# Unread products on TensorE during the arithmetic of two BatchNorms in a graph-network kernel

## The chip, the cores and the metric

The kernel runs as one program on all 8 cores of one Trainium2 chip, four on each of its two dies. Each core computes 4 of the 32 batch elements of the result; the first two layers are needed over the whole batch, for the statistics of a BatchNorm, and every core computes them in full. No core waits for another. The metric is the device time of the slowest core in microseconds (us), median over runs.

## The reference

Four residual graph layers on x (32 batch elements, 256 nodes, 128 features), each followed by a LayerNorm:

```python
x = _layernorm(x + _L0_gnn_ref(x, adj, ...))   # Laplacian product, 4-head attention, MLP
x = _layernorm(x + _L1_gnn_ref(x, adj, ...))   # normalised adjacency, MLP with two BatchNorms
x = _layernorm(x + _L2_gnn_ref(x, adj, ...))   # masked attention with refinement
x = _layernorm(x + _L3_gnn_ref(x, adj, ...))   # two graph convolutions, LSTMs over windows
```

The change lies in the second of them:

```python
agg = jnp.einsum('nm,bmd->bnd', A_hat, features)
x = agg.reshape(-1, d)
h = jax.nn.relu(_batchnorm(x @ W1.T + b1, g1, be1))     # 256 hidden features
out = h @ W2.T + b2
out = _batchnorm(out, g2, be2)                          # 128 features
```

A `_batchnorm` takes mean and variance over all 32 x 256 rows, so nothing after it can start before the last row ahead of it is there.

## The kernel before, in words

Everything is float32, laid out by hand for five engines with semaphores; each engine has one instruction stream in a fixed order.

**Stage A** (to about 526 us). For each of the 32 batch elements, the first layer and the first product of the second. The order of steps on each engine is a table written by hand (`ORDER_A`, `FIRST`), run by `bodies` (L1030 for TensorE). The last steps on TensorE are `agg` (L1012, two calls with the normalised adjacency, into `Hb`, which is PSUM bank 7; ScalarE copies it to `aggT`) and `l1` (L1017, two calls of 256 columns, weights `V1`, line of the instruction L1021). ScalarE copies each result of `l1` into `Hall` (L730), and VectorE takes statistics of every second one (`bnH`, L1404).

**First BatchNorm.** VectorE aggregates the statistics (L1428, L1430), GpSimd takes the inverse root (`root`, L516 and L517, after the wait in L598), VectorE makes scale and shift (`scale_shift`, L1414 to L1419), and ScalarE waits for these in L739. TensorE has nothing to do.

**The second product.** The hidden features are treated in NCH = 16 chunks of 512 columns. For each chunk ScalarE applies scale, shift and ReLU (`aff`, L745, two instructions), TensorE multiplies by `V2` (`mm2`, L1033, two calls that accumulate, L1038, into banks 0 and 1 in turn), and VectorE takes statistics (`ev`, L1442; for the first two chunks it also keeps this core's own rows, L1440). TensorE's part is:

```python
def mm2(c, par):
    pt.wait_ge(B_["aff"], c + 1)
    wait(pt, B_["ev"], c - 1)
    for k in range(HC):
        mm = pt.matmul(bank[par][:], V2[:, k, :], ..., start=(k == 0), stop=(k == HC - 1))
```

**Second BatchNorm.** The same with one column: L1447 and L1448 on VectorE, L516 and L517 on GpSimd, L1414 to L1421 on VectorE. Again TensorE has nothing to do.

**Stage C** (from about 567 us). The third and fourth layer for this core's 4 batch elements, ordered by a planner of due times (`by_clock`). It opens with `z` on ScalarE (L753, scale and shift, one instruction for each element) and `zt` on TensorE (L1046, turns them back, instructions at L1049, banks 4 to 7), then sums, statistics and a LayerNorm on VectorE (L1455, L1265, L1268, L1274), `yt` on TensorE (instructions at L901), and the query and key products (L1058, L1059), the first dense work of the stage.

A call `pt.matmul` in float32 appears in the trace as two MATMULs, each with a LDWEIGHTS of its own.

Of the kernel before, what the change touches and what calls it, by code (L numbers as in the profile page):

```python
# [17 lines left out]
B = 32  # L18
CORES = 8
OWN = B // CORES  # L20
N = 256
# [91 lines left out]
def wait(eng, s, v):  # L113

    if v > 0:
        eng.wait_ge(s, v)
# [66 lines left out]
def build(nc, t, out):  # L183

    with ExitStack() as ctx:
        def sb(name, shape, dt=F32, scope=ctx):
            return scope.enter_context(nc.sbuf_tensor(name, shape, dt))
# [4 lines left out]
        def sems(prefix, names):  # L192
            return {k: sem(f"{prefix}_{k}") for k in names}
# [4 lines left out]
        A_T = sb("A_T", [P, J, N])  # L198
# [4 lines left out]
        ident = sb("ident", [P, P])  # L203
# [123 lines left out]
        bank = [ctx.enter_context(nc.psum_tensor(f"bank{i}", [P, 512], F32)) for i in range(8)]  # L327
# [28 lines left out]
        act = sems("act", ["x1t", "hi", "v", "R", "x2t", "gelu", "agg", "l1"])  # L356
# [20 lines left out]

        UNITS = [(p, st) for p in range(1, SKIP + 1) for st in range(p)]
        NU, NF = len(UNITS), sum(st > 0 for _, st in UNITS)

        def later_steps(u):
            return sum(st > 0 for _, st in UNITS[:u])
# [425 lines left out]
        def _(pt):  # L808
# [57 lines left out]
            for k in range(SQUARINGS):  # L866
# [10 lines left out]
                for m in range(J):  # L877
                    bk = (Sb, Pb)[k % 2][m]
                    for c in range(J):
                        mm = pt.matmul(bk[:, 0:N], src[:, c, m * P:(m + 1) * P], src[:, c, :],  # L880
                                       start=(c == 0), stop=(c == J - 1))
# [151 lines left out]
# [5 lines that stand above are left out]
                    mm = pt.matmul(bank[par][:], V2[:, k, :], H[k].rearrange("p (c n) -> p c n", c=NCH)[:, c, :],  # L1038
                                   start=(k == 0), stop=(k == HC - 1))
                mm.then_inc(pe["l1"], 1)  # L1040

            for c in range(NCH):
                mm2(c, c % 2)


            def zt(b):  # L1046
# [526 lines left out]
```

## Time and profile before

| what | us |
|---|---|
| time before, median of 3 runs | 678.61 (676.87 to 683.0) |
| the profiled execution, its own time | 678.71 |
| its span, slowest core (core 0) | 676.9 |
| outside the span (678.71 less 676.9) | 1.8 |
| spans of the eight cores | 672.0 to 676.9 |

The span is the time from the first to the last instruction of a core. TensorE's granted clock is given as a share of full speed, 1.00 for 2.4 GHz and 0.50 for 1.2 GHz; a figure between these is the mean of a stretch with both. The time of a record of TensorE includes the latency of its end, so the pace of a series is read from the starts of its groups. The profile page shows the slowest core.

### The profile page before, as it was taken

Reading aid. Unit: us, or ns where it says so; the run is one execution under the profiler, and the core shown is the slowest. Engines: PE = TensorE matmul, PEld = TensorE weight load, DVE = VectorE, ACT = ScalarE, POOL = GpSimd, SP = SyncE. Lnnn points to the kernel's source line nnn. Section 1 sums busy time; section 2 is a strip of 40 time slices with the busy share of each in tenths; the row PEclk is TensorE's granted clock in tenths of the full one; section 3 lists DMA queues with packets and bytes.
Section 4 is the critical chain, followed back from the end, with each engine's and each line's share of the span. In section 5 each row is a group of like instructions: output and inputs, shape, how many; then the busy total and the mean of one; then the engine's idle time right before and its main releaser. Section 6 shows DMA issues by size and latency. Waiting matters only on the chain.

```text
span 676.9 us, 13356 instructions; the slowest of 8 cores (672.0 to 676.9 us)
## 1 busy us (share of the span) xinstructions
PE 554.3 (82%) x3542; PEld 442.4 (65%) x3542; DVE 485.7 (72%) x1815; ACT 449.0 (66%) x1211; POOL 321.8 (48%) x577
## 2 busy tenths in 40 slices
PE   4999887798888888888887888898855595989993
PEld 3899786566666666666676776676643242776883
DVE  4423438989899999999999999988865346573435
ACT  1443368878878878878878878888742671617552
POOL 1212533676775776676676766665564003130001
PEclk9999899989999999999999999999999697889987
DMA  8910123232322331322322422421100000000001
GB/s 195 324 35 1 47 62 97 61 90 59 73 76 59 87 79 45 98 63 61 99 63 58 100 63 55 100 57 47 45 0 2 0 0 0 1 1 0 1 1 31
DMA packets 38330, 39.57 MB, mean 58 GB/s; under 512 B 6768, under 2 KB 33136, under 8 KB 37616
## 3 DMA queue, kind: packets, MB, share of 16 engines
q1 hardware_dynamic: 38256, 38.72, 22.3%
q8 instruction: 30, 0.49, 0.3%
q14 instruction: 44, 0.36, 0.2%
HBM read 13.00 MB, written 0.52 MB: 20 GB/s over the span
## 4 chain that ended last, share of the span: by engine, by line
DVE 30%; PE 27%; ACT 17%; issue 14%; POOL 11%; DVEq 1%; POOLq 0%; ACTq 0%
PE bank L1119 6%; PE bank L1038 5%; ACT Ex L681 4%; DVE bn L1265 4%; PE bank L880 4%; POOL rs L517 4%; DVE bank L1331 4%; DVE n L1379 3%; DVE u L1389 3%; PE bank L849 3%; ACT L719 2%; ACT L716 2%; DVE bnH L1404 2%; ACT hT L716 2%; PE bank L909 2%
## 5 line engine op out<-in xcount | busy, mean ns | idle before, releaser
L681 ACT ACTIVATE Ex<-bank,nmax 128x256 f32<-128x256 f32 x256 | 119.8, 480 | 24.8 <-DVE nmax L1331 24.2
L1331 DVE CUSTOM_DVE_ANT_0 bank<-bank,MaskBias 128x256 f32<-128x256 f32 x256 | 102.3, 441 | 11.1 <-PE bank L944 10.1
L693 ACT ACTIVATE PTs<-bank 128x512 f32<-128x512 f32 x128 | 75.9, 606 | 19.1 <-PE bank L956 18.2
L956 PE MATMUL bank<-ident,Ex 128*128 128x128 f32 x512 | 72.7, 274 | 6.3 <-ACT Ex L681 2.7
L517 POOL TENSOR_TENSOR rs<-ve,nhalf 128x2 f32<-128x2 f32 x104 | 73.4, 706 | 8.2
L944 PE MATMUL bank<-Stack 96*128 96x256 f32 x256 | 65.8, 338 | 5.2 <-ACT Ex L681 3.6
L956 PEld LDWEIGHTS bank<-ident,Ex 128*128 128x128 f32 x512 | 58.6, 141 | 11.4 <-ACT Ex L681 9.8
L681 ACT ACTIVATION_READ_ACCUMULATOR Ex<-bank,nmax 128x1 f32 x256 | 53.9, 210 | 0.0
L516 POOL TENSOR_TENSOR ve<-mv,eps 128x2 f32<-128x2 f32 x104 | 20.5, 197 | 67.0 <-DVE mv L1268 66.1
L944 PEld LDWEIGHTS bank<-Stack 96*128 96x128 f32 x256 | 41.6, 190 | 13.1 <-issue 10.9
L1265 DVE BATCH_NORM_STATS2 bn<-u 128x6 f32<-128x128 f32 x192 | 46.7, 285 | 2.8
L504 POOL TENSOR_TENSOR Hall<-rows,Yt 128x512 f32<-128x512 f32 x16 | 20.8, 1300 | 58.0 <-ACT Yt L631 58.0
L909 PE MATMUL bank<-AhT,Xn 128*128 128x256 f32 x128 | 38.2, 424 | 8.7 <-POOL Xn L586 7.4
L1119 PE MATMUL bank<-Hall,Wih 128*128 128x128 f32 (+3 forms) x144 | 38.1, 416 | 2.8 <-DVE Hall L1517 2.7
L1379 DVE SCALAR_TENSOR_TENSOR n<-u,mv,rows 128x128 f32<-128x128 f32 x64 | 35.7, 597 | 6.2 <-POOL rs L517 6.1
L998 PE MATMUL bank<-x2T,W1g 128*128 128x256 f32 x128 | 34.5, 392 | 4.6 <-ACT x2T L707 4.6
L1274 DVE TENSOR_SCALAR n<-u,mv,rs 128x128 f32<-128x128 f32 x64 | 29.8, 505 | 9.6 <-POOL rs L517 9.5
L909 PEld LDWEIGHTS bank<-AhT,Xn 128*128 128x128 f32 x128 | 23.0, 200 | 20.9 <-POOL Xn L586 14.2
L1038 PE MATMUL bank<-Hall,weights 128*128 128x512 f32 x64 | 30.8, 646 | 7.0 <-ACT Hall L745 7.0
L1008 PE MATMUL bank<-weights,hT 128*128 128x128 f32 x256 | 35.3, 283 | 1.1 <-ACT hT L716 1.1
L1331 DVE DVE_READ_ACCUMULATOR2_ANT nmax<- 128x1 f32 x256 | 35.7, 139 | 0.0
L527 POOL TENSOR_TENSOR rs<-ve,nhalf 128x2 f32<-128x2 f32 x32 | 26.5, 829 | 18.6 <-DVE ve L1290 18.6
(235 smaller groups left out, 1444.7 us busy)
## 6 DMA issues: line engine op xcount, KB each, us to landing
Stack<-QK SPq DMA_DIRECT2D x384, 64.0 KB, 2.0
Xring<-in_x SPq DMA_DIRECT2D x16, 256.0 KB, 3.2
Hall<-in_xT SPq DMA_DIRECT2D x1, 2048.0 KB, 22.5
weights<-in_weights SPq DMA_DIRECT2D x1, 1152.0 KB, 13.5
Hall<-in_xT SPq DMA_DIRECT2D x1, 1024.0 KB, 16.2
Wih<-in_L_gnn_WihT SPq DMA_DIRECT2D x1, 1024.0 KB, 24.9
Whh<-in_L_gnn_WhhT SPq DMA_DIRECT2D x1, 1024.0 KB, 27.2
Hall<-in_xT SPq DMA_DIRECT2D x1, 768.0 KB, 10.3
```

The costliest lines, as they stand in the source:

```text
L517: return g.tensor_tensor(out_, tmp, nhalf[:, 0:n_], ALU.pow)
L681: e = a.activation(Ex[h % 2][:, j, :], Sb[h % 2][:, j * N:(j + 1) * N], ACT.Exp, scale=-1.0, bias=nmax[:, h, j:j + 1], accum_out=rsum[par] ...
L693: a.activation(PTs[par][:, :, h, :], Pb[h % 2][:].rearrange("p (k n) -> p k n", k=J), ACT.Copy)\
L909: mm = pt.matmul(bk[:, 0:N], lhs[:, c, :], rhs[:, c, :], start=(c == 0), stop=(c == J - 1))
L944: mm = pt.matmul(Sb[h % 2][:, j * N:(j + 1) * N], Stack[par][0:COPIES * HD, h, 0, j * P:(j + 1) * P], Stack[par][0:COPIES * HD, h, 1, :], ...
L956: mm = pt.transpose(Pb[h % 2][:, k * N + j * P:k * N + (j + 1) * P], Ex[h % 2][:, j, k * P:(k + 1) * P], ident[:])
L1008: mm = pt.matmul(Wb[par][:, j * P:(j + 1) * P], hT[par][:, c, j * P:(j + 1) * P], W2[:, c, :], start=(c == 0), stop=(c == HC - 1))
L1038: mm = pt.matmul(bank[par][:], V2[:, k, :], H[k].rearrange("p (c n) -> p c n", c=NCH)[:, c, :], start=(k == 0), stop=(k == HC - 1))
L1119: return pt.matmul(shaped(bank[4 * s + gi], p), wt[:, p - 1, gi, :], rhs, start=start, stop=stop)
L1265: chain(d.bn_stats(bn[k][:, j, :], u[:, j, :]))
L1331: e = d.tensor_tensor_reduce(o, o, MaskBias[:, j, :], -1.0, LARGEST, ALU.add, ALU.min, nmax[:, h, j:j + 1])
L1379: e = d.scalar_tensor_tensor(n3[:, j, :], u3[par][:, j, :], mv[2][:, j, 0:1], row["L0_gnn_g3"][:], ALU.subtract, ALU.mult)
```

## The change

TensorE's stream gets a wait and 14 products between the last step of stage A and the first chunk of the second product, and 8 more products behind the last chunk. Each is one call of 256 columns: the identity is the stationary operand, the first half of the transposed adjacency `A_T` moves, and the result goes into bank 7, where nothing reads it. The wait is for ScalarE's last copy out of bank 7 in stage A (`act["agg"]` at 32). The next to write bank 7 is `zt` of the fourth element, later in the same stream.

```diff
+            def keep_going(times):
+
+                for _ in range(times):
+                    pt.matmul(bank[7][:, 0:N], ident[:], A_T[:, 0, :], start=True, stop=True)
+
+            pt.wait_ge(act["agg"], B)
+            keep_going(14)
             for c in range(NCH):
                 mm2(c, c % 2)
+            keep_going(8)
```

## Rows read from the trace of the kernel before

**Rows 1.** The page: TensorE's busy time, and its granted clock in 40 slices
```profile
PE 554.3 (82%) x3542; PEld 442.4 (65%) x3542; DVE 485.7 (72%) x1815; ACT 449.0 (66%) x1211; POOL 321.8 (48%) x577
...
PEclk9999899989999999999999999999999697889987
```

**Rows 2.** The view of the cores: span and mean granted clock
```profile
core 0: 676.9 us, clock 0.961
...
core 3: 676.3 us, clock 0.954
...
die 0 (median of its cores): 676.2 us, clock 0.956
die 1 (median of its cores): 672.9 us, clock 0.963
```

**Rows 3.** The chain that ended last, core 0, around both BatchNorms: start, us, what
```profile
524.40 1.78 PE bank L1021 x4
...
533.20 30.86 PE bank L1038 x64
...
567.11 0.61 ACT Hall L753
...
567.76 0.70 PE bank L1049 x2
```

**Rows 4.** Stretches of core 0: start:end, length, TensorE busy, granted clock, DMA
```profile
522.40:525.70 3.30, 2.83 (x7) 0.50 0.00 0
525.80:529.10 3.30, 0.36 (x2) 1.00 0.00 0
529.20:533.20 4.00, 0.00 (x1) 0.50 0.00 0
533.20:539.30 6.10, 6.10 (x7) 0.50 0.00 0
539.40:564.00 24.60, 24.60 (x58) 1.00 0.00 0
564.10:566.60 2.50, 0.00 (x0) 1.00 0.00 0
566.75:567.75 1.00, 0.00 (x0) 0.50 0.00 0
```

**Rows 5.** The timeline of core 0: start, us, engine, instructions
```profile
499.66 1.03 PE L1021 MATMUL bank<-aggT,weights 128*128 128x256 f32 x4
500.53 1.03 PE L998 MATMUL bank<-x2T,W1g 128*128 128x256 f32 x4
...
531.63 22.65 ACT L745 ACTIVATE Hall<-Hall,shH,scH 128x512 f32<-128x512 f32 x32 [4.83 <-DVE shH L1419]
...
573.59 1.20 PE L901 MATMUL bank<-ident,y 128*128 128x128 f32 x4 [3.66 <-DVE y L1274]
...
577.15 1.06 PE L1058 MATMUL bank<-Hall,weights 128*128 128x256 f32 x2
...
578.00 1.06 PE L1059 MATMUL bank<-Hall,weights 128*128 128x256 f32 x2
```

**Rows 6.** Stretches of core 3 and of core 4, TensorE, same columns as rows 4
```profile
core 3: us, PE busy (x), PEclk, DMA share, GB/s
...
525.00:530.00 5.00, 2.07 (x4) 0.50 0.00 0
530.00:540.00 10.00, 5.89 (x9) 0.57 0.00 0
...
core 4: us, PE busy (x), PEclk, DMA share, GB/s
530.00:540.00 10.00, 8.56 (x17) 0.78 0.00 0
```

**Rows 7.** The timeline of core 3 around the second BatchNorm
```profile
567.81 2.17 PE L1049 MATMUL bank<-ident,Hall 128*128 128x128 f32 x8 [3.72 <-ACT Hall L753]
573.39 1.20 PE L901 MATMUL bank<-ident,y 128*128 128x128 f32 x4 [3.42 <-DVE y L1274]
```

## The prediction

> **What bounds the kernel now.** I began with the page. TensorE is busy 82% of the span, more than any other engine, and its granted clock stands at 9 or above in all slices up to the 31st; below 8 it is in the 32nd and 34th (about 524 to 541 and 558 to 575 us) and in the last, at the output [rows 1]. The first two are the two BatchNorms. The view of the cores shows that the slowest core sets the time: core 0 with 676.9 us, core 3 close behind with 676.3, while die 1 has a median of 672.9 [rows 2]. A saving on core 0 alone is therefore worth at most 0.6 us.
>
> The chain that ended last shows what is on the path of core 0 here [rows 3]. The last product of stage A starts at 524.40 and ends at 526.18. The arithmetic of the first BatchNorm follows, and the second product starts at 533.20: 7.02 us in which TensorE has nothing. Then all of the 64 records of L1038 are on the chain, 30.86 us to 564.06. The second BatchNorm takes from there to the first turning at 567.76, 3.70 us without work for TensorE.
>
> The stretches of core 0 show the price [rows 4]. The clock was 0.50 in 522.40 to 525.70, after an idle stretch, came back to 1.00 with the work of that stretch, and fell to 0.50 at about 529.15, 3.0 us after the last product. It was still 0.50 when the second product began, and stayed there for 6.1 us of unbroken work. From 539.4 to 564.0 it was 1.00. After the second product it held 1.00 for 2.5 us of idleness and was 0.50 at 566.75.
>
> **Part 1, the 14 products.** What they cost in time of TensorE. L1021 and L998 are the same shape, 256 columns, two calls and four records: their starts are 0.87 us apart at full clock, so a record takes 0.2175 us and a call 0.435 us; at the lower clock L1058 and L1059 are 0.85 us apart for two records, 0.425 us each, 0.85 us a call [rows 5]. 14 calls are 28 records: 6.09 us at full clock, 11.9 us at half. The idle stretch is 7.02 us [rows 3]. The wait ahead of them costs nothing: it is for a copy by ScalarE that the last `l1` has needed already. Nothing is queued behind it but the products. Neither VectorE, ScalarE nor GpSimd waits for them, so the arithmetic of the BatchNorm stays as long as it is; the extra instructions bring no DMA of data. Bank 7 is read by nobody at that time.
>
> Core 0, where the clock is 1.00 at 526.18: the products end at 526.18 + 6.09 = 532.3, 0.9 us before the second product is due. The clock then falls neither at 529.15, as TensorE was working, nor in an idle stretch of 0.9 us, since before it held for 2.5 us and more of idleness [rows 4]. The second product begins at full clock. What was done in 6.15 us at half takes 3.08 us: **minus 3.1 us**. Does another engine then set the pace? ScalarE applies ReLU in 22.65 / 32 = 0.708 us an instruction, 1.42 us a chunk [rows 5]; TensorE at full clock needs four records of 512 columns, twice the columns of L1021, 4 x 0.43 = 1.7 us. TensorE stays the bound, and the full 3.1 us come through.
>
> Core 3: the clock was 0.50 through all of 525 to 530 and its mean in 530 to 540 was 0.57 [rows 6]. Its second product started at 540 less 5.89 = 534.1 (work is unbroken from there), and the low part of 530 to 540 is 20 x 0.43 = 8.6 us, to 538.6. So 4.5 us of its work ran at half, worth 2.25 us. Its products start at the low clock, at 534.1 less 7.0 = 527.1. Its last two steps keep it at work from about 525, but for half a microsecond, so the clock rises during the products, not after them. On core 0 it rose 3.3 us and more after work began at 522.06, and 6.15 us after 533.20: between these lies the rise here. I take 4 us after 525, at 529: 1.9 us at half are 4.5 records, the other 23.5 take 5.1 us, end at 534.1, in time. With 6.15 us it rises at 531.2: 9.6 records at half, 18.4 at full, end 535.2, which is 1.1 us late, and the gain is 1.15. So core 3 gains **2.25, between 1.15 and 2.25**. Core 4 as an example of die 1: start 540 less 8.56 = 531.4, low until 530 + 20 x 0.22 = 534.4, 3.0 us, worth 1.5. The other five lie between these and core 0. Die 1 is 3 us ahead as it is [rows 2].
>
> One rule of the Trainium skill speaks against filling. The row first: on core 0 dense products of 512 columns ran for 24.6 us at a granted clock of 1.00 while the other cores ran the same program [rows 4]. "TensorE: Matmul & The Clock Gate", the section on the clock gate, says that a die on which three or more cores run dense matmuls is limited to 13/16 of the clock after 5 to 20 us. By the row, 6 us more of it change nothing; by the rule, an estimate from the page's figure, 24.6 us of work would take 3/13 longer, 5.7 us. The sum goes by the row.
>
> **Part 2, the 8 products.** They begin at full clock, after the second product: 16 x 0.2175 = 3.5 us, against 3.70 us to the first turning [rows 3]. They end 0.2 us before it is due and delay nothing. What do they give? The clock would stay 1.00 into `zt`. Core 3 already shows this case: its clock was still high in most of `zt`, and its eight turnings took 2.17 us; from the first of them to the first of `yt` it took 573.39 less 567.81 = 5.58 us [rows 7], where core 0, at half clock, took 573.59 less 567.76 = 5.83 [rows 3, 5]. So **0.25 us** on core 0 and nothing on core 3. Behind `zt` TensorE is idle for 3.4 to 3.7 us [rows 5, 7] and has little to do after that, so the clock falls then, later than before, and the query and key products start at half clock as now. Bounds: 0 and 0.5 us. At half clock the eight would take 6.8 us, 3.1 more than the gap; but half clock needs a fall within the second product, and 24.6 us at 1.00 show none.
>
> **What moves by luck.** Query and key products started at half clock at about 576.9 and two pairs are at 0.85 us [rows 5]. When the clock rises in them depends on where it is caught: stage C comes 2 to 3 us earlier, and the rise may fall earlier or up to some 3 us later against the work, worth minus 1.7 to plus 1.5 us on a core. Over eight cores the slowest takes rather the bad side: plus 0.4.
>
> **The sum.** Core 0: 676.9 - 3.1 - 0.25 = 673.6. Core 3: 676.3 - 2.25 = 674.05, now the slowest. With 0.4 for the luck 674.45, and 1.8 around the span gives 676.25; I say **676.2**. The profiled execution took 678.71, the median of the runs 678.61, so no correction is needed: 2.4 us faster, 0.4%. A measurement of this kernel tells about 1% from no change, and this is within it.
>
> **The rivals.**
> A, *unread products don't hold the clock*. The change then does not do what it says. For it: no stretch of the trace shows products of the identity alone. Against it: L1021, of the same shape, brought the clock back in 522.4 to 525.7. Price: core 0 does 13.5 records at full until 529.15, 14.5 at half take 6.2 us, end 535.3, 2.1 us late; those 2.1 us at half would have given half as much at full, so 1.05 us later in the end. Core 3 starts at half: 11.9 us, end 539.0, 4.9 us late, and its clock rises only after that: 676.3 + 4.9 = 681.2, with 1.8 some **683.0**, slower. It decides from 7.0 / 28 = 0.25 us a record upwards. The Trainium skill, in the same page's part on PE-mode transposes, says that transposes don't count as busy for the clock; the products here are ordinary ones with the identity, and no row tells whether they fall under it. 8%.
> B, *late rise*. Products that start at half on several cores overrun (core 3: 1.1 us late), and query and key products fall on the bad side (1.5): core 3 at 676.3 - 1.15 + 1.5 = 676.65, time 678.5, no change. For it: eight cores, and one is enough. Against: it asks for both at once on a core that was slow already. 14%.
> C, *stage C stays warm*. The clock holds over the gap behind `zt`, and the query and key products run at full: 3.4 us at half become 1.7. Core 3: 674.05 - 1.7 = 672.3, time **674.2**; on both sides of luck down to 672.5. Against it: clocks fell in gaps of 3.0 us. 6%.
> D, *a lower clock under load*, the mechanism of the rule above: if the products tipped the following 24.6 us to the lower level throughout, 24.6 us more, 703. 2%.
> The forecast, both parts as worked out, 70%, with 674.5 to 677.8 as its own range.
>
> **How the numbers follow.** The range reaches down to C's better end, 672.5, and up through B to between B and A, 680.0: A's 683.0 and D stay outside. Faster by over 1% would be under 671.8: 3%. Slower by over 1% would be above 685.4: D and the far end of A, 3%. Within 1%: 94%.
>
> **What would show it.** In the trace after: 28 records more between L1021 and L1038, starts 0.2175 us apart on core 0; L1038 beginning 7.0 us after the last L1021 on all cores, or up to 1.1 us later where the clock was low; granted clock 1.00 from its first record; L1038 in 27.7 us in place of 30.86; 16 records behind it that end before L1049; `zt` to `yt` in 5.6 us on every core; the query and key products still in part at half. Wrong would be: a clock of 0.50 at the start of L1038 (A), L1038 more than 8 us after L1021 (B), 0.2175 us records in L1058 from the first (C), L1038 at neither pace (D).

## The result, and the profile after

The kernel with the change takes 676.77 us, median of 22 runs, against 679.34 us for the kernel before, also 22 runs, taken beside them. The ratio is 0.9966 with a 95% interval of 0.9951 to 0.9981: 0.34% faster, 2.3 us, clear of noise and within the 1% of the forecast. Forecast were 2.4 us. Medians are over all runs; in a few of them one die is at a lower granted clock and 2 to 6% slower, and ratios, intervals and the means over cores below leave these out. The profiled execution took 676.69 us with a span of 674.9.

The page of the kernel after, the lines that answer to [rows 1]:

```profile
PE 566.2 (84%) x3586; PEld 453.6 (67%) x3586; DVE 487.0 (72%) x1815; ACT 448.6 (66%) x1211; POOL 320.2 (47%) x577
...
PEclk9999999988999999989999999999988898889987
```

TensorE is busy for 11.9 us more and the kernel is faster: 44 records more, 28 and 16, as expected. (The page before is that of core 0, this one of core 4.) The digits below 8 in the 32nd and 34th slice are gone; what is left of them is an 8. In the view of the cores, beside [rows 2]:

```profile
core 3: 670.1 us, clock 0.968
core 4: 674.9 us, clock 0.962
...
die 0 (median of its cores): 671.0 us, clock 0.969
die 1 (median of its cores): 671.8 us, clock 0.968
```

The 3.3 us by which die 0 was behind die 1 before are gone, but that is not shown to be the work of the change: over 27 runs of the kernel before, taken with the experiments on one chip, die 0 less die 1 lay anywhere between -4.3 and 3.6 us. The slowest core is now one of die 1. Its timeline on TensorE, core 4 (L1045 are the unread products, L1057 is `zt`, L1066 and L1067 are the query and key products):

```profile
524.81 2.07 PE L1021 MATMUL bank<-aggT,weights 128*128 128x256 f32 x4 [0.47 <-ACT aggT L725]
526.68 6.74 PE L1045 MATMUL bank<-A_T,ident 128*128 128x256 f32 x28
533.91 27.80 PE L1038 MATMUL bank<-Hall,weights 128*128 128x512 f32 x64 [0.49 <-ACT Hall L745]
561.55 3.62 PE L1045 MATMUL bank<-A_T,ident 128*128 128x256 f32 x16
565.43 1.91 PE L1057 MATMUL bank<-ident,Hall 128*128 128x128 f32 x8 [0.27 <-ACT Hall L753]
571.01 1.20 PE L901 MATMUL bank<-ident,y 128*128 128x128 f32 x4 [3.67 <-DVE y L1282]
```

L1038 starts 7.03 us after the end of L1021 (524.81 + 2.07), as before, so the products delay nothing, and takes 27.80 us where core 0 took 30.86 before [rows 3]. All eight cores show 27.79 or 27.80. The stretches of the same core (start:end, length, busy, granted clock, DMA) answer to [rows 4]:

```profile
524.30:527.60 3.30, 2.83 (x8) 0.50 0.00 0
527.70:533.90 6.20, 5.72 (x27) 1.00 0.00 0
533.91:561.70 27.79, 27.79 (x65) 1.00 0.00 1
561.80:565.20 3.40, 3.36 (x16) 1.00 0.00 0
...
574.56:578.95 4.39, 4.39 (x12) 0.50 0.00 0
```

Core 4 came out of stage A at half clock. The rise fell into its first unread products, about 1 us after they began, and the second product found 1.00. The margin was thinner elsewhere: on cores 0 and 2 the clock rose 1.8 us into the products, these took 7.09 us in all, and L1038 still started 7.03 us after L1021, with some 0.15 us to spare. The last line is the part of the query and key products that stays at half.

Two other things differ between the cores. The first is when stage A is over: the last L1021 ended between 523.90 us (core 3) and 526.88 us (core 4), a spread of 3.0 us that was there before as well (524.08 to 527.08), with the cores in another order. The second lies in stage C. Core 3 and core 4 do the same `a0` (L909, 16 records) behind the same 2.46 us of idleness, core 3 first:

```profile
595.41 3.72 PE L909 MATMUL bank<-A_T,x 128*128 128x256 f32 x16 [2.46 <-DVE x L1282]
```

```profile
598.16 5.41 PE L909 MATMUL bank<-A_T,x 128*128 128x256 f32 x16 [2.46 <-DVE x L1282]
```

1.7 us by the state of the clock alone. Before, `a0` took 5.38 to 5.41 us on all eight cores; now it takes 3.72 us on five of them. From the first query product to the end of the span the cores needed 98.2 to 100.3 us (before: 98.8 to 99.8).

### The profile page after: what moved, and what is told of

It reads as the page before. It is cut to its first block, busy times and chain, and to the rows that moved or that the text cites. A ratio compares the mean times of both kernels' runs of the same rounds, so it can differ in the third digit from the quotient of the medians.

```text
span 674.9 us, 13444 instructions; the slowest of 8 cores (670.1 to 674.9 us)
## 1 busy us (share of the span) xinstructions
PE 566.2 (84%) x3586; PEld 453.6 (67%) x3586; DVE 487.0 (72%) x1815; ACT 448.6 (66%) x1211; POOL 320.2 (47%) x577
## 4 chain that ended last, share of the span: by engine, by line
PE 29%; DVE 29%; ACT 17%; issue 13%; POOL 10%; DVEq 1%; POOLq 0%; ACTq 0%
PE bank L1127 6%; ACT Ex L681 5%; PE bank L880 4%; PE bank L1038 4%; DVE bn L1273 4%; DVE bank L1339 3%; DVE n L1387 3%; POOL rs L517 3%; DVE u L1397 3%; PE bank L849 3%; PE bank L909 3%; ACT L719 2%; ACT L716 2%; DVE bnH L1412 2%; ACT hT L716 2%
## 5 line engine op out<-in xcount | busy, mean ns | idle before, releaser
L909 PE MATMUL bank<-AhT,Xn 128*128 128x256 f32 x128 | 39.7, 437 | 7.8 <-POOL Xn L586 7.0
L909 PEld LDWEIGHTS bank<-AhT,Xn 128*128 128x128 f32 x128 | 24.0, 209 | 21.1 <-POOL Xn L586 13.2
L974 PE MATMUL bank<-PTs,V 128*32 128x256 f32 x512 | 37.1, 410 | 0.0
L1021 PE MATMUL bank<-aggT,weights 128*128 128x256 f32 x128 | 35.4, 401 | 1.2 <-ACT aggT L725 0.9
```

The lines of the kernel that those rows point to most:

```text
L909: mm = pt.matmul(bk[:, 0:N], lhs[:, c, :], rhs[:, c, :], start=(c == 0), stop=(c == J - 1))
L974: mm = pt.matmul(Ob[h * HD:(h + 1) * HD, 0:N], V[par][:, k, h * HD:(h + 1) * HD], PTs[par][:, k, h, :], start=(k == 0), stop=(k == J - 1), ...
```

## The experiments

Each is compared with runs of the kernel before on the same chip (three chips in all); diffs are against the kernel after unless said otherwise.

**Only the 14 products.**

```diff
             for c in range(NCH):
                 mm2(c, c % 2)
-            keep_going(8)
```

> The 14 products stay, the 8 behind the second product go. My theory: the gain is the second product at full clock, so nearly all of it stays: L1038 begins 7.0 us after the last L1021, takes 27.8 us on every core, the granted clock falls about 2.5 us after it and zt runs at half; ratio to the kernel before 0.997, time 676.9, at most 0.25 us above the full change. Rival, both parts carry: without the 8 products zt and what follows come over 1 us later and the ratio is 0.9985 or more.

Measured: 676.75 us, ratio 0.9971 (0.9958 to 0.9984). Within noise the whole gain is there. In its slowest core, 0:

```profile
533.67 27.80 PE L1038 MATMUL bank<-Hall,weights 128*128 128x512 f32 x64 [0.37 <-ACT Hall L745]
565.19 2.17 PE L1056 MATMUL bank<-ident,Hall 128*128 128x128 f32 x8 [3.72 <-ACT Hall L753]
570.96 1.20 PE L901 MATMUL bank<-ident,y 128*128 128x128 f32 x4 [3.61 <-DVE y L1281]
```

From `zt` to `yt` it is 5.77 us here, and 5.58 with the 8 products (571.01 less 565.43). Only two of eight cores show more than 5.6. On the other six the clock held over the 3.72 us of idleness unaided and fell 0.4 to 1.4 us into `zt`, so there my expectation that `zt` would run at half was wrong. Core 7, where `zt` began at 566.17:

```profile
562.46:566.17 3.71, 0.00 (x0) 1.00 0.00 0
566.17:566.60 0.43, 0.43 (x2) 1.00 0.00 0
566.70:568.30 1.60, 1.60 (x6) 0.50 0.00 0
```

One thing stays open: the mean span of all eight cores is 673.2 us over these runs and 672.5 us over those of the full change, but on different chips, so it is not shown whether the 8 products give more in stage C than `zt` tells.

**Only the 8 products.**

```diff
             pt.wait_ge(act["agg"], B)
-            keep_going(14)
             for c in range(NCH):
```

> The 14 products go, the 8 stay. My theory: the second product begins at half clock again on all cores, L1038 takes 29.1 to 30.9 us, and only the 0.25 us ahead of stage C are gained: ratio 0.9995 to 1.000, no difference to be measured. Rival, both parts carry: ratio 0.9985 or less.

Measured: 679.25 us, ratio 1.0003 (0.9993 to 1.0013), no difference. Its slowest core, 6, has L1038 as before:

```profile
535.07 30.10 PE L1038 MATMUL bank<-Hall,weights 128*128 128x512 f32 x64 [7.12 <-ACT Hall L745]
565.01 3.62 PE L1045 MATMUL bank<-A_T,ident 128*128 128x256 f32 x16
568.90 1.91 PE L1056 MATMUL bank<-ident,Hall 128*128 128x128 f32 x8 [0.27 <-ACT Hall L753]
```

The eight cores show 29.2 to 30.4 us for L1038. My theory stands against "both parts carry".

**Twice as many in the first gap.**

```diff
-            keep_going(14)
+            keep_going(28)
```

> 28 unread products in place of 14 during the first BatchNorm: 56 records, 12.2 us at full clock against 7.0 us of idleness. My theory: TensorE is on the path there and gains only the clock, so what overruns is paid in full: L1038 begins 12.2 to 13.2 us after the last L1021, 5.2 to 6 us later than with 14, at clock 1.00, takes 27.8 us, and the time is 676.8 + 5.5 = 682.3, ratio 1.005. Rival, ScalarE with its ReLU is the bound of the second product: then the overrun is made good while TensorE works off the chunks that lie ready, L1038 takes 25 us or less and the time is within 3 us of that of the change.

Measured: 682.32 us, ratio 1.0051 (1.0033 to 1.0069). The slowest core:

```profile
524.46 2.07 PE L1021 MATMUL bank<-aggT,weights 128*128 128x256 f32 x4 [0.47 <-ACT aggT L725]
526.33 13.11 PE L1045 MATMUL bank<-A_T,ident 128*128 128x256 f32 x56
539.28 27.69 PE L1038 MATMUL bank<-Hall,weights 128*128 128x512 f32 x64
```

L1038 waits for nobody any more, starts 12.75 us after L1021's end, and takes the same 27.7 us although the chunks of ScalarE lay ready. So TensorE is the bound of the second product, and what goes past the 7.03 us, 5.7 us here, is paid in full: the time is 5.5 us above that of the change.

**Half as many in the first gap.**

```diff
-            keep_going(14)
+            keep_going(7)
```

> 7 unread products in place of 14 during the first BatchNorm: 3.05 us at full clock, and 4.0 us of idleness ahead of L1038. My theory: it is the idleness just ahead of L1038 that decides; 4.0 us is more than the 3.0 us after which the clock of core 0 fell before, so on most cores it is 0.50 again when L1038 begins, L1038 takes 28.5 to 31 us there, and the slowest of the eight gains little: ratio 0.9985 to 1.000. Rival, some work in the gap is enough: clock 1.00 at L1038 on all cores, ratio 0.997.

Measured: 678.34 us, ratio 0.9993 (0.9977 to 1.0009). Cores 0 and 2 had 27.80 us in L1038, the other six 29.25 to 29.49. Core 4, timeline and stretches:

```profile
525.35 4.08 PE L1045 MATMUL bank<-A_T,ident 128*128 128x256 f32 x14
532.59 29.49 PE L1038 MATMUL bank<-Hall,weights 128*128 128x512 f32 x64 [3.15 <-ACT Hall L745]
```

```profile
530.00:532.00 2.00, 0.00 (x0) 1.00 0.00 0
532.00:534.00 2.00, 1.41 (x4) 1.00 0.00 0
534.00:536.00 2.00, 2.00 (x4) 0.50 0.00 0
```

The ratio came as expected, the detail did not: on core 4 the clock was still 1.00 when L1038 began and fell 1.4 us into it. The fall comes behind the idleness, even if work has begun again. Idleness of 3.15 us was too long on this core and 2.78 us was not on core 0. Some work in the gap is not enough; what is left idle ahead of the work must be short.

The ratio says less than these lengths. In this run the two slowest cores, 4 and 5, also spent 13.1 and 15.2 us of stage C at a granted clock of 0.81, which is neither of the two levels and has no place in my theory. Core 4:

```profile
585.72:598.84 13.12, 10.73 (x78) 0.81 0.01 2
```

That costs up to 3/16 of the stretch, some 2.5 us (an estimate from the row), and one of these two cores was the slowest in every run counted. The mean span of the eight cores is 1.0 us under that of the kernel before.

**Turnings in place of products.** The fill is done with PE-mode transposes of the same data, two for each product.

```diff
                 for _ in range(times):
-                    pt.matmul(bank[7][:, 0:N], ident[:], A_T[:, 0, :], start=True, stop=True)
+                    for j in range(J):
+                        pt.transpose(bank[7][:, j * P:(j + 1) * P], A_T[:, 0, j * P:(j + 1) * P], ident[:])
```

> Each of the 22 unread products becomes two turnings (PE-mode transposes) of 128 columns of the same data: 56 and 32 records in place of 28 and 16, by the timeline of before about 0.11 us each at full clock, so the same 6.1 and 3.5 us. My theory, turnings count for the clock as products do: granted clock 1.00 when L1038 begins, 27.8 us for it, ratio 0.997. Rival, after what the Trainium skill says of transposes: they don't count, the clock is 0.50 when L1038 begins, on cores whose clock is low at the end of stage A the turnings take up to 11.9 us and L1038 begins up to 4.9 us late; ratio 1.003 to 1.006.

Measured: 678.63 us, ratio 0.9987 (0.9977 to 0.9998), between the two. But the kernel was not what I had reckoned: a turning is one record, not two, so the fill took half the time. Core 6:

```profile
526.77 4.02 PE L1046 MATMUL bank<-ident,A_T 128*128 128x128 f32 x28
534.00 29.49 PE L1038 MATMUL bank<-Hall,weights 128*128 128x512 f32 x64 [3.21 <-ACT Hall L745]
```

Cores 6 and 7, with 3.21 and 3.97 us left idle, had 29.49 and 29.21 us in L1038; the other six, with 2.75 to 3.10 us, had 27.80. Core 2 had the longest of these:

```profile
533.75 27.80 PE L1038 MATMUL bank<-Hall,weights 128*128 128x512 f32 x64 [3.10 <-ACT Hall L745]
```

No fixed length can be read from this. In the kernel before, TensorE was idle for 2.95 us ahead of the last `agg` on core 0, and the clock was at half from 522.4 [rows 4]; on all eight cores it fell around this `agg`, behind 2.94 or 2.95 us of idleness with scattered work ahead of it:

```profile
522.06 1.87 PE L909 MATMUL bank<-AhT,Xn 128*128 128x256 f32 x4 [2.95 <-POOL Xn L586]
```

The run looks like half the fill of products. To tell a short fill from a fill of the wrong kind, the same with four turnings for each product:

```diff
-                    for j in range(J):
+                    for j in [0, 1, 0, 1]:
```

> Each of the 22 unread products becomes four turnings of 128 columns. In the run with two, a turning was one record and not two, so they took 3.1 us at full clock and left 2.75 to 3.97 us of idleness ahead of L1038; now they are 56 records, 6.1 us. My theory, turnings count for the clock and only the idleness left decides: clock 1.00 at L1038 on all eight cores, L1038 27.8 us, ratio to the kernel before 0.997. Rival, turnings hold the clock worse than products: some cores are at 0.50 in L1038 again (two of eight with half as many), or reach it late; ratio 0.9985 or above.

Measured: 677.78 us, ratio 0.9989 (0.9975 to 1.0004). The clock is as my theory had it, on all eight cores 1.00 and 27.79 or 27.80 us for L1038. Core 2, which left stage A at half clock and came back to 1.00 among the turnings:

```profile
528.20 7.04 PE L1046 MATMUL bank<-ident,A_T 128*128 128x128 f32 x56
```

```profile
528.20:529.70 1.50, 1.50 (x9) 0.50 0.00 0
529.80:535.40 5.60, 5.45 (x50) 1.00 0.00 0
```

The ratio is above the 0.997 expected, though its interval and that of the change overlap. In the profile the excess of the slowest core, 3, lies behind the first query product, 101.0 us to the end. There cores 0 to 3 had the granted clock of 0.81 again, for 4.3 to 4.9 us; core 3:

```profile
585.85:590.10 4.25, 3.68 (x28) 0.81 0.00 0
```

The mean span of the eight cores is 1.9 us under that of the kernel before, and was 1.8 us under it with the 14 products alone, each on its own chip. So no cost of turnings against products is seen; the slowest core's ratio does not rule one out.

**The other gaps.** The rule that came out of these is: fill what is idle ahead of dense work, up to the moment when the work is due. Two gaps with a fall of the clock behind them had been left: in stage A ahead of `agg`, and in stage C between `zt` and `yt`.

```diff
             def yt(b):
+                if b == 0:
+                    keep_going(8, 0)
                 pt.wait_ge(dc["y"], b + 1)
```

(`keep_going` gets the bank as a second argument.)

> The change, and 8 more unread products (bank 0) between zt and yt in stage C, where TensorE is idle for 3.4 us. My theory: they take 3.5 us at full clock, yt stays 5.6 us behind zt, the clock is 1.00 through the turnings of y and the query and key products, whose low stretch of 3.0 to 5.1 us after the change goes; 1.5 to 2.5 us less on each core, ratio to the kernel before 0.9935, time 675.0. Rival: TensorE is busy less than half of the time between the turnings of y, so the clock falls in them all the same and the query and key products start at half: ratio 0.9965 as with the change.

Measured: 675.31 us, ratio 0.9952 (0.9935 to 0.9969). Core 0:

```profile
567.67 3.62 PE L1045 MATMUL bank<-A_T,ident 128*128 128x256 f32 x16
571.51 0.95 PE L901 MATMUL bank<-ident,y 128*128 128x128 f32 x4 [0.22 <-DVE y L1284]
573.58 0.44 PE L901 MATMUL bank<-ident,y 128*128 128x128 f32 x2 [1.11 <-DVE y L1284]
...
574.85 0.60 PE L1068 MATMUL bank<-Hall,weights 128*128 128x256 f32 x2
575.28 0.59 PE L1069 MATMUL bank<-Hall,weights 128*128 128x256 f32 x2
```

The pairs are 0.43 us apart in place of 0.85. That held on five cores; on the other three the clock fell in the thin work between the turnings and 3.4 us passed at half. In the trace each theory was right on some of the cores. The time does not tell them apart: the interval holds both 0.9935 and 0.9965, and against the change alone, 0.9966 (0.9951 to 0.9981), no further gain is clear of noise.

```diff
+AHEAD = {B - 3: 8, B - 1: 6}
...
             def agg(b, par):
+                if b in AHEAD:
+                    keep_going(AHEAD[b], 0)
                 pt.wait_ge(pool["xn"], b + 1)
```

> The change, and in stage A 8 unread products ahead of agg of element 29 and 6 ahead of agg of element 31 (bank 0), where TensorE waits for GpSimd for 3.8 and 2.95 us. My theory: agg and l1 of element 31 are on the chain and take 2.07 us each at half clock, 1.13 at full; with the clock held both gain, 1.9 us, and 0.5 to 1 us in the steps after agg of element 29: ratio to the kernel before 0.993, time 674.5. Rival: the idleness is then longer or the products overrun, as the clock is low when they start, and agg starts later than GpSimd is ready: ratio 0.9965 or above.

Measured: 675.10 us, ratio 0.9942 (0.9921 to 0.9963). The last steps of stage A on its slowest core, 5 (L1016 are unread products, L910 is `agg`, L1029 is `l1`):

```profile
520.33 2.75 PE L1016 MATMUL bank<-A_T,ident 128*128 128x256 f32 x12
523.43 1.13 PE L910 MATMUL bank<-AhT,Xn 128*128 128x256 f32 x4 [0.35 <-POOL Xn L587]
525.04 1.13 PE L1029 MATMUL bank<-aggT,weights 128*128 128x256 f32 x4 [0.47 <-ACT aggT L726]
```

`agg` and `l1` take 1.13 us each where core 4 took 2.07 for L1021 above, and on all eight cores the clock is 1.00 from here to the end of L1038. The interval holds the 0.993 expected and leaves out, by little, the rival's 0.9965.

Both together:

> The change with both additions, in stage A and in stage C. Mine: they lie in different stretches and add up: 1.8 us and 2.5 us below the change, ratio to the kernel before 0.990, time 672.5. Rival: what the clock gives in one place it takes in a later one, as the stages behind shift (the length of what follows the query and key products was between 98.2 and 100.3 us after the change, with 0 to 6.8 us of it at half clock), and the sum is less than half of the two.

Measured: 673.85 us, ratio 0.9916 (0.9895 to 0.9936). That fits with the two adding up: 0.9966 less 0.0014 and 0.0024 is 0.9928, inside the interval, while less than half of the sum, 0.9947 or more, is outside. The 0.9966 is from another chip and each of these differences is itself hardly clear of noise, so more than that is not shown. On its slowest core, 0, the clock fell among the turnings of y again (pairs 0.85 us apart from 573.03), so these gaps and the one ahead of `a0` were filled too (diff against the run with both):

```diff
             def yt(b):
-                if b == 0:
-                    keep_going(8, 0)
+                keep_going([8, 0, 2, 1][b], 0)
...
             def a0(b):
+                if b == 0:
+                    keep_going(5, 0)
                 pt.wait_ge(dc["x6"], b + 1)
```

> Both additions, and in stage C further unread products in the gaps between the turnings of y (2 ahead of the third, 1 ahead of the fourth) and ahead of a0 (5, in 2.5 us of idleness). My theory: the query and key products, at half clock on some cores with the two additions alone (3.4 us on three of eight), and a0 run at full on all cores; 1.7 us less where the clock fell before, on the slowest core 1 to 2 us: ratio to the kernel before 0.989, time 672.0. Rival: these gaps lie on cores that are not the slowest, or the products overrun where the clock is low already: ratio 0.9916 as without them, or worse.

Measured: 671.01 us, ratio 0.9883 (0.9870 to 0.9897), faster than both kernels, over 1% faster than before. The slowest core, 1:

```profile
569.78 1.03 PE L1016 MATMUL bank<-A_T,ident 128*128 128x256 f32 x4
571.07 0.44 PE L902 MATMUL bank<-ident,y 128*128 128x128 f32 x2 [0.26 <-DVE y L1288]
...
591.17 2.32 PE L1016 MATMUL bank<-A_T,ident 128*128 128x256 f32 x10
593.80 3.72 PE L910 MATMUL bank<-A_T,x 128*128 128x256 f32 x16 [0.30 <-DVE x L1288]
```

`a0` takes 3.72 us on all eight cores, and their spans lie between 665.8 and 668.9 us, 3.1 us apart; after the change it was 4.8 us. From the first query product to the end they need 95.7 to 96.8 us.

## Why the prediction held

**The bound and the path.** The second product is on the path and TensorE is its pace: shown by the run with 28 products, where an overrun of 5.7 us on the slowest core came out as 5.5 us of time, 682.32 less 676.77.

**Part 1.** The main terms held. A record of the fill is 0.2175 us apart at full clock, L1038 starts 7.03 us behind L1021 and takes 27.80 us (forecast 27.7). The gain was forecast as 3.1 us on core 0 and 2.25 on core 3; L1038 lost 3.05 and 2.18 us there, and 1.4 to 3.05 us of length over the eight cores, 2.07 us on average. The gain in time was 2.3 us.

Two readings were wrong. I had the work of core 3 begin at about 525, as [rows 6] show four records from 525 on; those are the last `l1` alone, and its `agg` had begun at 522.47. The rise "4 us after work began" and the late bound with its 1.1 us of delay were counted from the wrong moment. Counted from `agg`, the clock of the kernel after rose 3.6 us (core 5) to 6.2 us (core 0) later, so on most cores past my 4 us and at the longest at the 6.15 of the bound, and that was still in time. The late rise of rival B, with L1038 1.1 us late, occurred on no core; in the run with the 14 products alone two cores were 0.1 us late. And the granted clock on the page is not at 9 or above in all slices up to the 31st: the 5th and the 9th are an 8 [rows 1]. Nothing in the sum hangs on this.

**Part 2.** 0.25 us on a core where `zt` would run at half, nothing elsewhere: borne out by `zt` to `yt` of 5.77 and 5.83 us on two cores without the 8 products and 5.58 or 5.59 on all eight with them, and by the ratio 1.0003 of the 8 products alone.

**Luck.** The gain agrees within 0.1 us (2.4 forecast, 2.3 measured) and the slowest span within 0.5 (674.45 and 674.9), but which core is the slowest, and why, came out otherwise. I had named core 3 as the slowest; it ended at 670.1 us, 4 us below its 674.05, of which 3.2 us lie ahead of the change, as its stage A was over at 523.90 in place of 527.08. The slowest was core 4, for which the sum gives 672.7 less 1.5, so 671.2: its stage A was over at 526.88 in place of 524.40, 2.5 us later. The sum had no term for this. The 0.4 us for the query and key products was too small for core 4, which had 4.4 us of them at half clock (574.56 to 578.95) where it had 1.9 before, a loss of about 1.3 us. And `a0`, for which there was no term either, moves by 1.7 us with the clock and makes up most of the 2.5 us between core 0 and core 4. A single execution doesn't give the slowest of eight cores better than to about 1 us: 27 runs of the kernel before on one chip took 677.4 to 680.0 us.

**The rivals.** A fell: unread products raised the clock and held it. Core 4 went from 0.50 to 1.00 within them. Before, four cores (1, 2, 3 and 5) left stage A at half clock, and none came back until 4 us and more into L1038; core 1:

```profile
525.85:532.88 7.03, 0.00 (x1) 0.50 0.00 0
```

The rule of the Trainium skill behind A, in "TensorE: Matmul & The Clock Gate", PE-mode transpose, that transposes don't count as busy for the clock, is not borne out here: 56 turnings alone in the gap were followed by 1.00 on all eight cores, and the clock rose among them on core 2. C, a warm stage C, did not come by itself, but the last experiment shows that it is to be had and what it is worth.

D fell for the second product: it ran at 1.00 for 27.8 us on all eight cores at once, with fills on both sides, and so it did in every experiment whose fill held the clock. The limit to 13/16, about 0.81, of the page's section on the clock gate did not show in the profiles of the two kernels. It did show in those of the experiments, elsewhere: in stage A between 23.9 and 41.1 us, and in five of them in stage C between 578.8 and 600.7 us, for 3.5 to 15.2 us at a time. The rule speaks of a whole die; here it was at times two cores of a die, as 4 and 5 in the run with 7 products, while 6 and 7 ran on at full. What brings it about is open, and so is whether the kernel before has it on those chips too, as no profile of it was taken there.

## What to carry to other kernels

Ahead of dense work that waits for other engines, an engine whose clock falls when idle can be kept going with work that nobody reads, if it ends just before the real work is due. Too little loses the clock: 3.15 us left idle did, 3.10 did not, and behind scattered work 2.95 did, so leave well under that. What goes past is paid in full where the engine sets the pace. Price the fill at both levels of the clock, since it may start at the lower: 14 products took from 6.2 us (all at full) to 7.5 us (core 1 of the run with them alone), where 7.03 were free. Fill every such gap or expect the gain of one to be blurred by the others: the first gap gave 0.3%, all of them 1.2%. Compare more than the slowest core: its place changed from run to run, and the length of one step on all eight cores told more than the time.

## What the runs showed that I had not expected

The fall of the clock may come after work has begun again: at 534.0 on core 4 of the run with 7 products, 1.4 us into L1038, and in `zt` on six cores of the run without the 8 products. A float32 turning of 128 columns is one record of about 0.11 us, a call of a float32 product is two records. A granted clock of 0.81 stood for some microseconds on some cores of a die. And the slowest of eight cores moved with 1.7 us steps (16 records in 3.72 or 5.41 us) that lie 33 us behind the place of the change.
